# Three quarters of the value projection by seven half-size products in passes 1 to 3

## The edit

In passes 1 to 3 the first 8 v tiles stay as they were; the other 24 (six pairs of heads, three quarters of v) are made by the seven products, on the same four sums of x. For v the tokens are the stationary side: a product is 4 x 8 matmuls, each with a 128 x 128 block of tokens (or of a sum of tokens) as weights and 128 columns of the weight block as moving data. VectorE takes the snapshots for v, adding the bias in the same operation, and evicts the four tiles of a pair. The first product of the next pair stands ahead of P4 and P3 of the pair before, and the first q/k pair's P1 stands ahead of P4 and P3 of the last v pair. The sums of x come two per tile during the first 8 tiles. GpSimd loads the v weights of these pairs in the layout of the q/k pairs and makes their weight sums. The waits for all v evictions move to the third q/k pair, and that for the sums of x to the first P6 of v.

```diff
--- before.py
+++ after.py
...
-NGW = QK0 + NQ * NS + NG - FO0
-NCW = 4 + NQ + 8
+NVQ = 6
+NVG = QK0 - 4 * NVQ
+NCV = NVG // 8
+NQA = NVQ + NQ
+NGW = NVG + NQA * NS + NG - FO0
+NCW = NCV + NQA + 8
...
+def product_order():
+
+    turn = [(0, P1)]
+    for a in range(NVQ):
+        turn += [(a, slot) for slot in (P2, P6, P5, P7)]
+        turn += [(a + 1, P1), (a, P4), (a, P3)]
+    turn += [(NVQ, slot) for slot in range(1, NS)]
+    return turn + [(a, slot) for a in range(NVQ + 1, NQA) for slot in range(NS)]
+
+
+PRODUCT_AT = {what: at for at, what in enumerate(product_order())}
...
+                    src = wvq_in[n, :, :] if n < NVQ else wqk_in[n - NVQ, :, :]
                     for j in range(4):
                         b = BLK_IN[j]
                         gpsimd.dma_start(out=ring[sl][:, b * 1024:(b + 1) * 1024],
-                                         in_=wqk_in[n, :, j * 1024:(j + 1) * 1024]
+                                         in_=src[:, j * 1024:(j + 1) * 1024]
...
+                        if p > 0 and i == NVG - 1:
+                            weight_sums(p, 0)
...
+            def bias_v(p, a, half):
+
+                e = (a + 8 - NVQ) // 2
+                if a % 2 == 0 and half == 0:
+                    k = p * 8 + e
+                    vector.wait_ge(s_br[k % 2], 16 * (k // 2 + 1))
+                c0 = a % 2 * 256 + half * 128
+                return brow[(p * 8 + e) % 2][:, c0:c0 + 128].unsqueeze(1).broadcast_to(
+                    [128, 4, 128])
+
+            def snapshot_v(p, a, k):
+
+                slot = (P1, P6, P7)[k]
+                if a == 0:
+                    vector.wait_ge(s_ys[k], 16 * 8 * p)
+                else:
+                    vector.wait_ge(s_vev, p * 32 + NVG + (a - 1) * 4 + (1, 4, 2)[k])
+                vector.wait_ge(s_mm, mm_product(p, a, slot))
+                vector.tensor_tensor(blocks(xy[k]), blocks(bank_of("x", p, a)[:, :]),
+                                     bias_v(p, a, (0, 1, 1)[k]), ALU.add
+                                     ).then_inc(s_vsnap, 1)
+
+            def evict_vq(p, a, e):
+
+                half, s = TILES[e]
+                pair = a + 8 - NVQ
+                dst = bass.AP(vbuf(p), s * 4 * VM + pair * VP + half * 130,
+                              [[MT * VM, 128], [VM, 4], [1, 128]])
+                bank = bank_of(("w", "z5", "x", "z3")[e], p, a)
+                vector.wait_ge(s_mm, mm_product(p, a, (P2, P5, P4, P3)[e]))
+                if e == 2:
+                    other = bias_v(p, a, 0)
+                else:
+                    k = (0, 2, None, 1)[e]
+                    vector.wait_ge(s_vsnap, ((p - 1) * NVQ + a) * 3 + k + 1)
+                    other = blocks(xy[k])
+                vector.tensor_tensor(dst, blocks(bank[:, :]), other, ALU.add
+                                     ).then_inc(s_vev, 1)
+
+            def quads_v(p):
+                snapshot_v(p, 0, 0)
+                for a in range(NVQ):
+                    evict_vq(p, a, 0)
+                    snapshot_v(p, a, 1)
+                    snapshot_v(p, a, 2)
+                    evict_vq(p, a, 1)
+                    if a + 1 < NVQ:
+                        snapshot_v(p, a + 1, 0)
+                    evict_vq(p, a, 2)
+                    evict_vq(p, a, 3)
...
-                    if p > 0 and 8 <= i < 24:
-                        x_sums(p, i - 8)
+                    if p > 0 and i < 8:
+                        x_sums(p, 2 * i)
+                        x_sums(p, 2 * i + 1)
+                    if p > 0 and i == NVG:
+                        quads_v(p)
...
+                    if a < NVQ:
+                        tensor.wait_ge(s_vsnap, ((p - 1) * NVQ + a) * 3 + k + 1)
+                    else:
+                        tensor.wait_ge(s_snap, ((p - 1) * NQ + a - NVQ) * 3 + k + 1)
...
+                def weights(k):
                     w0 = BLK_AT[slot] * 1024 + k * 128
+                    return ring[c % 3][:, w0:w0 + 128]
+
+                def tokens(k, t0, n):
                     if slot in (P1, P2, P4):
                         x0 = (k if slot == P1 else 8 + k) * T + (512 if slot == P4 else 0)
-                        rhs = x[:, x0:x0 + 512]
-                    else:
-                        s0 = {P5: 0, P6: 1, P7: 2, P3: 3}[slot] * 4096 + k * 512
-                        rhs = sx[:, s0:s0 + 512]
-                    last = tensor.matmul(
-                        bank[:, :], ring[c % 3][:, w0:w0 + 128], rhs,
-                        start=(k == 0 and slot in (P1, P2, P5)), stop=(k == 7),
-                        skip_group_check=slot in (P6, P7, P4, P3))
+                        return x[:, x0 + t0:x0 + t0 + n]
+                    s0 = {P5: 0, P6: 1, P7: 2, P3: 3}[slot] * 4096 + k * 512
+                    return sx[:, s0 + t0:s0 + t0 + n]
+
+                fresh = slot in (P1, P2, P5)
+                add_on = slot in (P6, P7, P4, P3)
+                if a < NVQ:
+                    for m in range(4):
+                        for k in range(8):
+                            last = tensor.matmul(
+                                bank[:, m * 128:(m + 1) * 128],
+                                tokens(k, m * 128, 128), weights(k),
+                                start=(fresh and m == 0 and k == 0), stop=(k == 7),
+                                skip_group_check=True)
+                else:
+                    for k in range(8):
+                        last = tensor.matmul(
+                            bank[:, :], weights(k), tokens(k, 0, 512),
+                            start=(k == 0 and fresh), stop=(k == 7),
+                            skip_group_check=add_on)
                 last.then_inc(s_mm, 1)
+
+            def quads_v(p):
+                product(p, 0, P1)
+                for a in range(NVQ):
+                    product(p, a, P2)
+                    if a == 0:
+                        tensor.wait_ge(s_sx, p * 8)
+                    product(p, a, P6)
+                    product(p, a, P5)
+                    product(p, a, P7)
+                    product(p, a + 1, P1)
+                    product(p, a, P4)
+                    product(p, a, P3)
...
+                if qd > 0:
+                    product(p, a, P1)
+                product(p, a, P2)
...
-                            tensor.wait_ge(s_vev, (p + 1) * 32)
-                            tensor.wait_ge(s_sx, p * 8)
+                    if p > 0 and NVG <= i < FO0:
+                        if i == NVG:
+                            quads_v(p)
                             for qd in range(NQ):
+                                if qd == 2:
+                                    tensor.wait_ge(s_vev, (p + 1) * 32)
                                 quad(p, qd)
...
+        "w_vq": np.ascontiguousarray(pairs(L0_attn_Wv)[8 - NVQ:]),
```

More of the change, by code:

```diff
@@ L104, in mm_group, with mm_product, ts_base @@
 def mm_group(p, i):
-    if p == 0 or i < QK0:
+    if p == 0 or i < NVG:
         return mm_base(p) + i + 1
-    return mm_base(p) + QK0 + NQ * NS + i - FO0 + 1
-def mm_product(p, qd, slot):
-    return mm_base(p) + QK0 + qd * NS + slot + 1
+    return mm_base(p) + NVG + NQA * NS + i - FO0 + 1
+def product_order():
[6 more added lines that the diff above has]
+PRODUCT_AT = {what: at for at, what in enumerate(product_order())}
+def mm_product(p, a, slot):
+    return mm_base(p) + NVG + PRODUCT_AT[a, slot] + 1
+def ts_base(p, a):
+    return ((p - 1) * NQA + a) * 4
 def chunk_base(p):
@@ L126, in chunk_of @@
     p, ci = divmod(c - NCHUNK, NCW)
-    kind = "v" if ci < 4 else "quad" if ci < 4 + NQ else "fo"
-    return p + 1, kind, ci - {"v": 0, "quad": 4, "fo": 4 + NQ}[kind]
+    kind = "v" if ci < NCV else "quad" if ci < NCV + NQA else "fo"
+    return p + 1, kind, ci - {"v": 0, "quad": NCV, "fo": NCV + NQA}[kind]
 def chunk_done(c):
@@ L168, in banks_in_turn @@
         for i in range(NG):
-            if p > 0 and i == QK0:
-                for qd in range(NQ):
+            if p > 0 and i == NVG:
+                for a in range(NQA):
                     x, w, z = free
[L172 to L175, removed]
+                    take(("x", p, a), x)
+                    take(("w", p, a), w)
+                    take(("z5", p, a), z)
+                    take(("z3", p, a), z)
                     free[:] = [w, x, z]
-            if p > 0 and QK0 <= i < FO0:
+            if p > 0 and NVG <= i < FO0:
                 continue
@@ L243, in build_nc @@
     lnb_in = nc.dram_tensor("lnb", [128, NT], F32, kind="ExternalInput")
+    wvq_in = nc.dram_tensor("w_vq", [NVQ, 128, 4096], F32, kind="ExternalInput")
     identb_in = nc.dram_tensor("identb", [128, 128], BF16, kind="ExternalInput")
@@ L388, in build_nc @@
         s_snap = sem("snap")
+        s_vsnap = sem("vsnap")
         s_add = sem("add")
@@ L465, in transpose_x @@
                 if m == 0:
-                    sync.wait_ge(s_mm, mm_product(p - 1, NQ - 1, P3))
+                    sync.wait_ge(s_mm, mm_product(p - 1, NQA - 1, P3))
```

(105 more changed lines are left out.)

## What the kernel has to compute

```python
def attn(x):                       # H = 16 heads of 128, chunks of C = 128 tokens
    q, k, v = x @ Wq + bq, x @ Wk + bk, x @ Wv + bv
    qf, kf = elu(q) + 1, elu(k) + 1
    kv = einsum('bnchd,bnche->bnhde', kf, v)      # by chunk, then summed over the chunks before
    inter, z_inter = qf @ kv_ex, qf @ ksum_ex
    A = causal(qf @ kf.T)                         # within a chunk
    return ((inter + A @ v) / (z_inter + A.sum(-1) + 1e-6)) @ Wo + bo

def ffn(x):
    Wq = clip(round(W / mean(abs(W))), -1, 1)
    return (layernorm(x) * ln_w + ln_b) @ Wq

xn = layernorm(x)
y = x + attn(xn) * silu(ffn(xn))
```

## Where the time went without the edit

| | before |
|---|---|
| time, median of 3 runs | 2429.7 us |
| fastest run | 2422.57 us |
| the profiled execution's own time | 2432.99 us |
| its span on the slowest core | 2431.4 us |
| spans of the 8 cores | 2387.9 to 2431.4 us |
| busy: TensorE (PE) | 2336.5 us, 96% |
| busy: VectorE (DVE) | 1303.0 us, 54% |
| busy: ScalarE (ACT) | 750.6 us, 31% |
| busy: GpSimd (POOL) | 706.6 us, 29% |
| granted TensorE clock, 8 cores | 0.988 to 0.996 of full speed |

### Its profile

How to read it: one execution, slowest core, us unless ns; L and a number is a source line. 1 busy time by engine, 2 the same in 40 slices (tenths; PEclk the granted TensorE clock), 3 DMA queues, 4 the chain that set the end, 5 groups by cost and what they waited for, 6 DMA issues and landing times.

```text
span 2431.4 us, 40159 instructions; the slowest of 8 cores (2387.9 to 2431.4 us)
## 1 busy us (share of the span) xinstructions
PE 2336.5 (96%) x12746; PEld 1134.7 (47%) x12746; DVE 1303.0 (54%) x2675; ACT 750.6 (31%) x1337; POOL 706.6 (29%) x740
## 2 busy tenths in 40 slices
PE   5999999999999999999999999999799999999998
PEld 2445555444444455544444455553344445554443
DVE  5225877555532567655543276764444337765443
ACT  3145554224300455412210155532120025552000
POOL 0100000011112777411110577711111157761110
PEclk9999999999999999999999999999999999999999
DMA  8998776877742555669893455568997436566551
GB/s 201 197 221 189 163 174 155 200 209 222 170 100 51 93 88 90 152 175 229 175 193 61 65 97 92 105 131 206 188 194 153 74 63 94 93 122 143 152 151 70
DMA packets 208828, 346.71 MB, mean 143 GB/s; under 512 B 116464, under 2 KB 116464, under 8 KB 200432
## 3 DMA queue, kind: packets, MB, share of 16 engines
q0 software_dynamic: 70144, 201.36, 42.6%
q1 hardware_dynamic: 119040, 109.08, 17.9%
q10 hardware_dynamic: 19440, 33.69, 5.3%
HBM read 411.17 MB, written 41.94 MB: 186 GB/s over the span
## 4 chain that ended last, share of the span: by engine, by line
PE 85%; DMA 11%; DVE 2%; issue 1%; ACT 1%; ACTq 0%; DVEq 0%; POOL 0%; SPq 0%; POOLq 0%
PE pj L1316 45%; PE pj L1367 24%; PE pj L1333 9%; DMA y<-xys 5%; DMA xys<-x 2%; DMA big<-otok 2%; PE pa L1412 1%; PE px L1405 1%; DMA ring<-w_v 1%; PE px L1424 1%; PE po L1443 1%; PE po L1440 1%; DMA xln<-x 1%; PE pj L1470 1%; DVE bst L926 1%
## 5 line engine op out<-in xcount | busy, mean ns | idle before, releaser
L1316 PE MATMUL pj<-ring,big 128*128 128x512 bf16 x6144 | 1355.9, 383 | 47.5 <-DVE to L1190 22.6
L1316 PEld LDWEIGHTS pj<-ring,big 128*128 128x128 f16 (+1 forms) x6144 | 602.1, 99 | 779.2 <-issue 81.1
L1367 PE MATMUL pj<-big,ring 128*128 128x512 f16 x2688 | 608.6, 379 | 9.1 <-ACT xys L712 5.1
L1367 PEld LDWEIGHTS pj<-big,ring 128*128 128x128 bf16 x2688 | 253.9, 98 | 292.9 <-issue 13.9
L958 DVE TENSOR_TENSOR big<-pj,brow 128x512 bf16<-128x512 f32 x128 | 88.5, 691 | 302.5 <-PE pj L1316 302.5
L712 ACT COPY xys<-pj 128x512 f32<-128x512 f32 x144 | 84.1, 584 | 479.5 <-PE pj L1367 479.5
L1333 PE MATMUL pj<-big,ring 128*128 128x512 f16 x1024 | 230.9, 379 | 0.0
L628 POOL DMA_DIRECT2D y<-xys x128 | 73.4, 574 | 445.4 <-DVE xys L1198 420.7
L583 POOL DMA_DIRECT2D ring<-w_qk x192 | 104.0, 559 | 325.6 <-PE pj L1316 201.4
L1018 DVE SCALAR_TENSOR_TENSOR xys<-pj,lnr,xys 128x512 f32<-128x512 f32 x144 | 107.7, 748 | 147.2 <-ACT xys L712 112.9
L1176 DVE SCALAR_TENSOR_TENSOR tf<-pj,r,c_b 128x512 f32<-128x512 f32 x128 | 95.2, 747 | 167.8 <-PE pj L1316 144.9
(11 more groups left out here) (117 smaller groups left out, 2066.8 us busy)
## 6 DMA issues: line engine op xcount, KB each, us to landing
ring<-w_qk POOLq DMA_DIRECT2D x192, 256.0 KB, 6.1
ring<-w_v POOLq DMA_DIRECT2D x64, 512.0 KB, 12.5
stg<-w_f SPq DMA_DIRECT2D x32, 1024.0 KB, 7.9
ring<-wscf POOLq DMA_DIRECT2D x64, 512.0 KB, 7.8
ring<-w_o POOLq DMA_DIRECT2D x64, 512.0 KB, 10.9
xys<-x ACTq DMA_DIRECT2D x128, 256.0 KB, 5.0
y<-xys POOLq DMA_DIRECT2D x128, 256.0 KB, 7.0
xln<-x SPq DMA_DIRECT2D x28, 1024.0 KB, 9.5
```

The source lines that it names most:

```text
L1316: last = tensor.matmul(bank[:, :], src(k, m), ring[c % 3][:, k * 512:(k + 1) * 512], start=(k == 0), stop=(k == NT - 1))
L1367: last = tensor.matmul(bank[:, :], ring[c % 3][:, w0:w0 + 128], rhs, start=(k == 0 and slot in (P1, P2, P5)), stop=(k == 7), skip_group_ch ...
```

## On the chip

New time over old: 0.9873, so faster.

| | before | after |
|---|---|---|
| median, with the runs beside it | 2434.55 us (4 runs) | 2404.48 us (4 runs) |
| fastest run | 2422.57 us | 2399.46 us |
| ratio, 95% interval | | 0.9873 [0.9828, 0.9918] |
| span of the profiled execution, slowest core | 2431.4 us | 2405.8 us |
| mean span of the 8 cores, same executions | 2408.5 us | 2386.2 us |

By the ratio the kernel is faster by 1.3%, and its time is near the 2402 us predicted.

What follows compares the result with a forecast made beforehand. TensorE was taken to set the end in passes 1 to 3. Per pass 83.0 + 1.25 - 73.9 = 10.3 us less, 31 us in three, minus about 3 us for waits: 2402 us, 8 in 10 between 2386 and 2434.

Steps and rivals of the forecast that it cites:

- the drain: Between v and the first pair, TensorE waits for the last v eviction: 1.25 us in pass 2, removed by the change.
- TensorE sets the end in the v stage: Passes 1 to 3: TensorE sets the end; in pass 2's v stage the chain of waits is TensorE alone.
- The removed work, 83.0 us: v stage, each pass: 24 of 32 v tiles go, 384 matmuls of 512 columns at 0.216 us, 83.0 us.
- 1344 small matmuls at 55 ns, 73.9 us: v products, each pass: 1344 added matmuls of 128 columns, weight loads hidden, 55 ns each, 73.9 us.
- The way to a slower kernel: v products: 98 ns a matmul, 131.7 us a pass, about 2572 us; slower by over 2% had chance 0.09.
- VectorE, GpSimd and the banks keep up: Per v pair of about 12.3 us: VectorE needs under 5 us, GpSimd's weight sums 8.7 us plus loads; others keep up.
- 3 us taken off for short waits where stages meet: Where stages meet: short waits were expected to take about 3 us off the 31 us gain of three passes.

## Afterwards

### Why the prediction was right

The main cause of the outcome is less matmul work on TensorE, the engine that sets the end in the v stage. In each of passes 1 to 3, 384 matmuls of 512 columns (83.0 us) became 1344 of 128 columns (75.0 us), 23.8 us less in three passes; TensorE's busy time on the slowest core fell by 23.6 us (2336.5 to 2312.9 us). The kernel became faster by 25 us between the medians (2429.7 to 2404.5 us; the ratio, 0.9873 [0.9828, 0.9918], allows 20 to 42 us) and by 24 us in a second timing of the same kernel (0.9903 [0.9870, 0.9937]). With the 1.25 us of drain that went in each pass the sum would be 27.6 us; that the drain's 3.75 us reached the end is not shown.

- **TensorE sets the end in the v stage.** Right. With one product of each v pair computed twice, TensorE worked 32 us longer and the kernel took 2440 us, 29 to 36 us more than the changed kernel in its two timings and no less than the one before (1.0023 [0.9998, 1.0047]). TensorE's waits, added up over all causes, were 84.1 us before and 83.9 us after on the slowest core, so the matmul time that was saved was not waited away.
- **The removed work, 83.0 us, and the drain, 1.25 us a pass.** The removed work held. The stretch of 640 matmuls that the rate was read from is not all v stage: a pass's v has 32 x 16 = 512, and the other 128 are the last projection tiles of the pass before. They have the same form, so 0.216 us stands. The plain tiles lost 1152 = 3 x 384 matmuls and 248.0 us of busy time, 82.7 us a pass. The drain is gone from the chain, but TensorE's waits in all fell by only 0.2 us on the slowest core and 0.5 us in the mean of the eight. With the drain removed and the sums of x made early but all of v left plain, the kernel took 2426 us (0.9977 [0.9957, 0.9998]); the gain from that alone is a small part, 0.5 to 10 us.
- **1344 small matmuls at 55 ns, 73.9 us.** This is the term that was mis-sized, slightly: they took 75.0 us, 55.8 ns each. 55 came from two rows of 0.22 us for four matmuls, rounded down too far for a product of 1344; it made 1.1 us a pass, 3.4 us in all. If the time of a matmul is a straight line in its columns, the two rates of this case, 216.1 ns for 512 columns and 55.8 ns for 128, give (216.1 - 55.8) / 384 = 0.417 ns a column and 2.4 ns a matmul besides. By that line the 24,576 columns saved in a pass (12.5%) are worth 10.3 us, and the 960 extra matmuls at 2.4 ns give back 2.3 us. The Trainium skill, TensorE: Matmul & The Clock Gate, "Wait — 56ns, not 53.3ns?", states 55 to 56 ns for 128 columns and a fixed cost of about 2.5 ns a matmul; the trace agrees, with 55.8 and 2.4 ns.
- **The way to a slower kernel, a long run held to one 98 ns weight load.** It did not happen: 1280 matmuls in a row, each with its own weights, went at 55.8 ns, while a load lasted 98 ns. The Trainium skill, TensorE: Matmul & The Clock Gate, "Back-to-back issue gap", gives about 81 ns for 128 columns in a real stream of loads and matmuls. By that figure of the Trainium skill 1344 would take 109 us, an estimate, and the kernel would have been some 74 us slower than before the change; the measurement decides against it.
- **VectorE, GpSimd and the banks keep up.** Right, but it rests on the order, which the prediction took for granted in half a sentence (each operation of VectorE has another product running meanwhile). Its two sums of x in each of the first tiles did not all fit beside an eviction: the first four took 1.75 to 2.61 us each in place of 0.68, beside GpSimd's weight sums, yet TensorE did not wait for them. When a pair's P1 is put back behind P4 and P3 of the pair before, P4 waits 0.94 us for VectorE's copy of P7's bank in each of 18 pairs, 17.0 us, and the kernel takes 2428 us (0.9977 [0.9947, 1.0008]). So the arithmetic makes the gain, and without the early P1 most of it is spent again; with the early P1 and an eighth product, at 2440 us, there is none. The runs give 18 to 25 us for the early P1; more than the 17 us of waits is not shown.
- **3 us taken off for short waits where stages meet.** No such wait appeared: TensorE's waits for copies in the q/k stage are 5.1 us in both kernels, and none stands before a v product. By chance the 3 us made up for the small matmuls, which came out 3.4 us dearer, so the forecast gain of 28 us lies nearer to the measured 24 to 25 us than the 31 us that its other terms gave.

### What to carry to other kernels

Where a matmul engine is busy all through a stage, a scheme with seven products for eight gained here what the columns say less 2.4 ns for each extra matmul, so price it by column rate and count, from rows of the trace. In such a scheme look for the product that must add to a bank just copied: the copy (about 0.9 us here, with its hand-overs) is exposed in each pair unless an independent product stands there, and 18 exposed copies cost most of what the saved products gain. Rates read from rounded rows of a few matmuls should be taken from the longest unbroken run in the chain.

### What the runs showed of the hardware

The sums of x cost 0.68 us each in the kernel before. In the kernel after, the first four of a pass fall together with GpSimd's first weight sums. L1076 to L1082 are the sums of x, L983 the eviction of a plain v tile, L640 to L646 the weight sums. VectorE's timeline after, pass 2 (start us, us, engine, line):

```profile
1257.36 2.17 DVE L1076 TENSOR_TENSOR big<-big 128x1024 f16<-128x1024 f16 x1
1259.63 2.42 DVE L1078 TENSOR_TENSOR big<-big 128x1024 f16<-128x1024 f16 x1
1262.23 0.69 DVE L983 TENSOR_TENSOR big<-pj,brow 128x512 bf16<-128x512 f32 x1 [0.17 <-DVE big L1078]
1262.84 1.75 DVE L1080 TENSOR_TENSOR big<-big 128x1024 f16<-128x1024 f16 x1
1264.51 2.61 DVE L1082 TENSOR_TENSOR big<-big 128x1024 f16<-128x1024 f16 x1
1267.04 0.68 DVE L983 TENSOR_TENSOR big<-pj,brow 128x512 bf16<-128x512 f32 x1
1267.64 0.68 DVE L1076 TENSOR_TENSOR big<-big 128x1024 f16<-128x1024 f16 x1
```

and GpSimd's:

```profile
1256.79 2.18 POOL L640 TENSOR_TENSOR ring<-ring 128x1024 bf16<-128x1024 bf16 x1
1259.11 2.40 POOL L642 TENSOR_TENSOR ring<-ring 128x1024 bf16<-128x1024 bf16 x1
1261.65 2.39 POOL L644 TENSOR_TENSOR ring<-ring 128x1024 bf16<-128x1024 bf16 x1
1264.18 2.39 POOL L646 TENSOR_TENSOR ring<-ring 128x1024 bf16<-128x1024 bf16 x1
```

Each of the four ends about 0.55 us after the GpSimd sum that ran beside it (1258.97 and 1259.53; 1261.51 and 1262.05; 1264.04 and 1264.59; 1266.57 and 1267.12), and GpSimd's sums rise from 2.12 to 2.40 us. Evictions out of PSUM in between keep their 0.69 us, and after GpSimd's last sum the sums of x are back at 0.68 us. With the sums of x as early but all of v left plain, and so no weight sums beside them, those of pass 2 took 0.68 to 0.69 us. The Trainium skill, SBUF — State Buffer, "SBUF: two separate sides", says that a VectorE instruction with two SBUF inputs and a GpSimd instruction that reads SBUF exclude each other for a whole instruction; the trace agrees. It cost nothing here: TensorE was busy without a gap from 1222.35 to 1355.70.

Idle time of TensorE also cost something afterwards. On the slowest core after, TensorE stood idle for 5.73 us before the stretch that leads into the v stage of pass 2:

```profile
1222.35 9.95 PE L1398 MATMUL pj<-ring,big 128*128 128x512 bf16 x32 [5.73 <-DVE tf L1252]
```

The 256 matmuls that followed took 58.30 us, where 256 x 0.216 is 55.3. Stretches of that core (us, busy of each engine, granted clock, DMA share, GB/s):

```profile
1280.65:1355.70 75.05, 75.05 (x1325) 74.11 (x1323) 29.53 (x43) 0.59 (x1) 62.47 (x48) 1.00 0.57 97
...
1222.35:1280.65 58.30, 58.30 (x259) 25.92 (x260) 41.15 (x54) 4.25 (x9) 16.05 (x16) 0.95 0.71 119
1222.35:1226.00 3.65, 3.65 (x9) 1.32 (x10) 1.15 (x2) 1.78 (x3) 0.00 (x0) 0.50 1.62 113
1226.00:1230.00 4.00, 4.00 (x15) 1.56 (x14) 0.73 (x2) 0.00 (x0) 0.00 (x0) 0.72 1.04 36
```

After the idle time the granted clock was 0.50, 1.2 GHz, for 3.65 us and 0.72 in the mean of the next 4.00 us. From 1230.00 on, and in the v products, it was 1.00, 2.4 GHz. That is the 3.0 us that the stretch took beyond 55.3.
